# Attention scores as float32r row tiles of two heads, the shifted softmax as a second pass

## The diff under test

The scores' operands become float32r: q and k are held as two parts each, and three products are stacked, 48 rows. Two heads of a group lie at partitions 0 and 64 and go to TensorE as two row tiles. A batch is now two heads by 404 queries instead of one head by 808, so a unit has four batches of the same size as before; in a unit's second slot (of two) the whole of `weigh` lies between two batches, in its first a fill does. ScalarE writes the high part, VectorE the low one; GpSimd's splitting is gone. The layer norm input `h` has three buffers instead of two. The bound is gathered over all images and looked at once at the end; if it is too large, all images are computed again with the shift.

```diff
-KB = 6
+KB = 3
 KR = KB * HD
 KS = KR + 2
...
-Q_PARTS = (0, 0, 1, 1, 0, 2)
-K_PARTS = (0, 1, 0, 1, 2, 0)
+Q_PARTS = (0, 0, 1)
+K_PARTS = (0, 1, 0)
...
-        f = sb("f", [128, 2, NP])
-        r = sb("r", [128, 2, NP])
-        parts = sb("parts", [128, 2, 3, NP], BF16)
-
-        Qs = sb("Qs", [KS, 2, 4, NP], BF16)
-        Ks = sb("Ks", [KS, 2, 4, NP], BF16)
+        parts = sb("parts", [128, 2, 2, NP], F32R)
+
+        Qs = sb("Qs", [64 + KS, 2, 2, NP], F32R)
+        Ks = sb("Ks", [64 + KS, 2, 2, NP], F32R)
...
-        FILLS = {3: ("conv", 0), 6: ("proj", 0), 8: ("proj", 1), 9: ("conv", 1), 10: ("conv", 2), 11: ("proj", 2),
-                 12: ("conv", 3), 15: ("proj", 3), 16: ("conv", 4), 17: ("conv", 5), 20: ("conv", 6),
-                 21: ("x2T", 0), 22: ("x2T", 1), 23: ("x2T", 2), 25: ("x2T", 3), 27: ("logits", 0), 28: ("xnT", 0),
-                 29: ("logits", 1), 30: ("xnT", 1), 31: ("lT", 0), 32: ("xnT", 2), 33: ("lT", 1), 34: ("xnT", 3),
-                 36: ("qk", 0), 39: ("qk", 1), 42: ("qk", 2), 43: ("disp", 0), 45: ("qk", 3), 46: ("xt", 0),
-                 47: ("xt", 1), 49: ("qk", 4), 51: ("hidden", 0), 52: ("qk", 5), 53: ("cT", 0), 56: ("v", 0),
-                 59: ("cT", 1), 60: ("v", 1), 63: ("yt", 0), 64: ("bound", 0), 67: ("y", 0), 71: ("v", 2),
-                 72: ("y", 1), 76: ("y", 2), 79: ("v", 3), 83: ("y", 3)}
-        PREPARES = ("conv", "xnT", "qk", "v", "bound")
-        AT = {fill: quarter for quarter, fill in FILLS.items()}
-        a_order = [FILLS[q] for q in sorted(FILLS) if FILLS[q][0] in PREPARES]
-        c_order = [FILLS[q] for q in sorted(FILLS) if FILLS[q][0] not in PREPARES]
+        FILLS = {0: [("conv", 0)], 2: [("conv", 1)], 4: [("proj", 0)], 6: [("proj", 1)], 8: [("proj", 2)],
+                 9: [("proj", 3)], 10: [("conv", 2)], 12: [("conv", 3)], 13: [("x2T", 0)], 14: [("conv", 4)],
+                 15: [("x2T", 1)], 16: [("conv", 5)], 17: [("x2T", 2)], 18: [("conv", 6)], 19: [("x2T", 3)],
+                 20: [("logits", 0), ("xnT", 0)], 21: [("lT", 0), ("xnT", 1)], 22: [("logits", 1), ("xnT", 2)],
+                 23: [("lT", 1), ("xnT", 3)], 24: [("qk", 0)], 25: [("cT", 0)], 26: [("qk", 1)], 27: [("disp", 0)],
+                 28: [("qk", 2)], 29: [("xt", 0)], 30: [("qk", 3)], 31: [("xt", 1)], 32: [("qk", 4), ("hidden", 0)],
+                 33: [("cT", 1)], 34: [("qk", 5)], 35: [("yt", 0)], 36: [("v", 0)], 37: [("y", 0)],
+                 38: [("v", 1), ("y", 1)], 39: [("y", 2)], 40: [("v", 2)], 41: [("y", 3), ("v", 3)]}
...
+        def images(engine, step):
+
+            for i in range(-1, B + 1):
+                step(i, i < B - 1, 0 <= i < B, i > 0, False)
+            engine.wait_ge(flag_ready, 1)
+            with engine.If(engine.value_load(flag[0:1, 0:1]) > 0):
+                for i in range(B - 1, 2 * B + 1):
+                    step(i, i < 2 * B - 1, B <= i < 2 * B, i > B, True)
...
+            def load_group(g, buf, signal):

                 for first, dst, which in ((0, Qs, Q_PARTS), (D, Ks, K_PARTS)):
                     src = scr_parts[first:first + D].rearrange("(h d) s n -> d h s n", d=HD)
-                    for b, part in enumerate(which):
-                        sp.dma_start(dst[HD * b:HD * b + HD, half], src[:, 4 * g:4 * g + 4, part])\
-                            .then_inc(sem[signal], 16)
-
-            def load_shift(g, half):
-                sp.dma_start(Qs[KR:KS, half], scr_shift[:, 4 * g:4 * g + 4])\
-                    .then_inc(sem[f"shift_loaded_{g}"], 16)
-
-            def load_for_maxima(a, half):
+                    for r in range(2):
+                        for b, part in enumerate(which):
+                            at = 64 * r + HD * b
+                            sp.dma_start(dst[at:at + HD, buf].bitcast(F32), src[:, 4 * g + r:4 * g + 4:2, part])\
+                                .then_inc(sem[signal], 16)
...
-                elif kind == "bound":
-
-                    pe.wait_ge(sem["bound_chain"], upto("bound_chain", a, 1))
-                    for c in range(3):
-                        last = mm(bank[0:1, 128 * c:128 * c + 128], top[:, c, 0:1], ident[:], start=True, stop=True,
-                                  skip_group_check=True)
-                    last.then_inc(sem["a_filled"], 1)
...
-            def scores(b, unit, j, half):
+            def scores(b, unit, pair, hf, kr):
                 g, tile = divmod(unit, NT)
-                n = 4 * unit + j
-
-                pe.wait_ge(sem["exp_done"], upto("exp_done", b, n - 1))
-                if tile == 0 and j == 0:
+                m, buf = rows(tile), (b + g) % 2
+                if tile == 0 and pair == 0 and hf == 0:
                     pe.wait_ge(sem[f"group_loaded_{g}"], upto(f"group_loaded_{g}", b, 192))
-                    pe.wait_ge(sem[f"shift_loaded_{g}"], upto(f"shift_loaded_{g}", b, 16))
-                for hf in range(2):
-                    last = mm(ps_s[0:rows(tile), n % 2, hf, 0:HF],
-                              Ks[:, (half + g) % 2, j, TS * tile:TS * tile + rows(tile)],
-                              Qs[:, (half + g) % 2, j, hf * HF:hf * HF + HF], start=True, stop=True)
+                    if kr == KS:
+                        pe.wait_ge(ones_placed, 128)
+                        pe.wait_ge(sem[f"shift_loaded_{g}"], upto_shifted(f"shift_loaded_{g}", b, 32))
+
+                pe.wait_ge(sem["exp_done"], upto("exp_done", b, 4 * unit + 2 * pair + hf - 1))
+                for r in range(2):
+                    last = mm(ps_s[0:m, hf, r, 0:HF], Ks[64 * r:64 * r + kr, buf, pair, TS * tile:TS * tile + m],
+                              Qs[64 * r:64 * r + kr, buf, pair, hf * HF:hf * HF + HF], start=True, stop=True,
+                              tile_position=(64 * r, 0))
                 last.then_inc(sem["s_filled"], 1)

-            def weigh(b, unit, half, hf):
+            def weigh(b, unit):
...

                 g, tile = divmod(unit, NT)
...
+                pe.wait_ge(sem["exp_done"], upto("exp_done", b, 4 * unit + 4))
+                if unit == 0:
+                    pe.wait_ge(sem["a_drained"], upto("a_drained", b, a_nth["v", 3]))
+                for hf in range(2):
+                    if tile == 0:
+                        pe.wait_ge(sem["o_bcast"], upto("o_bcast", b, 2 * g - 1 + hf))
+                    for j in range(4):
+                        last = mm(ps_o[32 * j:32 * j + HD + 1, hf, 0:HF], v[0:m, b % 2, tile, 4 * g + j],
+                                  probs[0:m, (b + unit) % 2, j, hf * HF:hf * HF + HF],
+                                  start=(tile == 0), stop=(tile == NT - 1), tile_position=(0, 32 * j))
+                    last.then_inc(sem["pv_done"], 1)
...
-            def step(i, prep, att, fin, parity):
-                for q in range(4 * UNITS):
-                    unit, j = divmod(q, 4)
+            def bounds():
+
+                pe.wait_ge(bound_chain, 1)
+                pe.wait_ge(sem["a_drained"], upto("a_drained", B, 0))
+                for c in range(3):
+                    last = mm(ps_a[0:B, 128 * c:128 * c + 128], top[:, c, 0], ident[:], start=True, stop=True,
+                              skip_group_check=True)
+                last.then_inc(bound_filled, 1)
+                pe.wait_ge(bound_chain, 5)
+                mm(ps_a[0:1, 0:B], most[:], ident[0:B, 0:B], start=True, stop=True).then_inc(bound_filled, 1)
+
+            def step(i, prep, att, fin, shifted):
+                kr = KS if shifted else KR
+                for s in SLOT:
+                    unit, pair = divmod(s, 2)
+                    if prep and shifted and s == 2 * (UNITS - 1):
+                        maxima(i + 1)
                     if att and unit + 1 < UNITS:
-                        scores(i, unit + 1, j, parity)
-                    if prep and q == 4 * (UNITS - 1):
-                        pe.wait_ge(sem["flag_ready"], upto("flag_ready", i + 1, 1))
-                        pe.sem_inc(sem["flag_seen"], 1)
-                        with pe.If(pe.value_load(flag[0:1, 1 - parity:2 - parity]) > 0):
-                            maxima(i + 1, 1 - parity)
-                        with pe.Else():
-                            pe.sem_inc(sem["m_filled"], PER["m_filled"])
+                        scores(i, unit + 1, pair, 0, kr)
                     if prep and unit + 1 == UNITS:
-                        scores(i + 1, 0, j, 1 - parity)
-                    if att and j in (1, 2):
-                        weigh(i, unit, parity, j - 1)
-                    if q in FILLS:
-                        if FILLS[q][0] in PREPARES:
+                        scores(i + 1, 0, pair, 0, kr)
+                    if att and pair == 1:
+                        weigh(i, unit)
+                        if unit + 1 < UNITS:
+                            scores(i, unit + 1, pair, 1, kr)
+                    if prep and pair == 1 and unit + 1 == UNITS:
+                        scores(i + 1, 0, pair, 1, kr)
```

(169 more changed lines are left out.)

350 lines of the change are left out of this document (144 added, 206 removed).

## What the kernel has to compute

```python
qkv = x @ qkv_w.T + qkv_b
qkv = qkv.reshape(B, N, 3, NUM_HEADS, hd).transpose(2, 0, 3, 1, 4)   # 12 heads of 16
q, k, v = (qkv[0], qkv[1], qkv[2])
attn = jnp.einsum('bhnd,bhmd->bhnm', q, k) * scale
attn = jax.nn.softmax(attn, axis=-1)
out = jnp.einsum('bhnm,bhmd->bhnd', attn, v)
out = out.transpose(0, 2, 1, 3).reshape(B, N, C)
return out @ proj_w.T + proj_b
```

## The kernel as it stood

| | before |
|---|---|
| time, median of 3 | 3934.21 us (3931.55 to 3934.43) |
| the profiled execution | 3931.08 us, its span 3929.3 us |
| TensorE matmuls busy | 3825.9 us (97%) |
| TensorE weight loads busy (beside matmuls) | 2096.2 us (53%) |
| ScalarE busy | 2511.8 us (64%) |
| VectorE busy | 1868.5 us (48%) |
| GpSimd busy | 494.3 us (13%) |
| granted TensorE clock, mean | 0.98 of full speed |

### One profiled run, no edit

How to read it: one execution, slowest core, us unless ns; L and a number is a source line. 1 busy time by engine, 2 the same in 40 slices (tenths; PEclk the granted TensorE clock), 3 DMA queues, 4 the chain that set the end, 5 groups by cost and what they waited for, 6 DMA issues and landing times.

```text
span 3929.3 us, 65464 instructions
## 1 busy us (share of the span) xinstructions
PE 3825.9 (97%) x25984; PEld 2096.2 (53%) x25984; DVE 1868.5 (48%) x5500; ACT 2511.8 (64%) x3297; POOL 494.3 (13%) x357
## 2 busy tenths in 40 slices
PE   5999999999999999999999999999999999999996
PEld 3455555555555555555555555555555555555543
DVE  3345445545445545444545445544445544445533
ACT  0666667666667666667666666666666666666671
POOL 1110111110111110111110111110111110111100
PEclk6999999999999999999999999999999999999996
DMA  2323322323322323322323232323232323232320
GB/s 80 71 52 65 72 58 66 70 58 65 71 59 64 72 58 65 69 61 62 74 58 65 67 63 60 76 59 65 65 65 59 77 59 65 62 68 58 63 36 13
DMA packets 153540, 247.04 MB, mean 63 GB/s; under 512 B 24890, under 2 KB 127592, under 8 KB 153204
## 3 DMA queue, kind: packets, MB, share of 16 engines
q1 hardware_dynamic: 153204, 242.51, 29.7%
HBM read 163.01 MB, written 80.65 MB: 62 GB/s over the span
## 4 chain that ended last, share of the span: by engine, by line
PE 96%; DVE 1%; ACT 1%; SPq 1%; issue 0%; DMA 0%; POOL 0%; POOLq 0%; ACTq 0%; DVEq 0%
PE ps_o L474 27%; PE ps_s L458 27%; PE ps_a L354 8%; PE ps_a L373 8%; PE ps_c L399 4%; PE ps_a L357 4%; PE ps_a L387 4%; PE ps_c L445 3%; PE ps_c L412 2%; PE ps_c L432 2%; PE ps_c L406 2%; PE ps_a L366 1%; PE ps_c L422 1%; PE ps_c L416 1%; PE ps_c L427 1%; PE ps_c L442 1%
## 5 line engine op out<-in xcount | busy, mean ns | idle before, releaser
L545 ACT ACTIVATE probs<-ps_s 115x808 f32<-115x808 f32 (+1 forms) x2688 | 2201.2, 841 | 1089.2 <-PE ps_s L458 1076.7
L458 PE MATMUL ps_s<-Qs,Ks 98*115 98x404 bf16 (+1 forms) x5376 | 1361.0, 346 | 13.6 <-ACT probs L545 9.1
L474 PE MATMUL ps_o<-probs,v 115*17 115x404 f32 (+1 forms) x10752 | 1174.8, 509 | 0.9 <-ACT probs L545 0.9
L458 PEld LDWEIGHTS ps_s<-Qs,Ks 98*115 98x115 bf16 (+1 forms) x5376 | 590.6, 132 | 771.1 <-issue 470.7
L474 PEld LDWEIGHTS ps_o<-probs,v 115*17 115x17 f32 (+1 forms) x10752 | 178.4, 95 | 407.1 <-issue 378.1
L354 PE MATMUL ps_a<-w_conv_sb,xa_sb 128*108 128x192 f32 (+1 forms) x1792 | 339.3, 332 | 27.1 <-DVE h L664 18.5
L354 PEld LDWEIGHTS ps_a<-w_conv_sb,xa_sb 128*108 128x108 f32 (+1 forms) x1792 | 285.9, 170 | 100.2 <-DVE h L664 62.4
L373 PE MATMUL ps_a<-xnT,w_qk_sb 96*128 96x404 f32 x768 | 314.0, 532 | 4.1 <-ACT f L562 3.5
L1001 POOL TENSOR_TENSOR parts<-r,const 128x808 bf16<-128x808 f32 x96 | 168.4, 1755 | 1181.3 <-DVE r L682 1181.3
L678 DVE CAST parts<-f 128x404 bf16<-128x404 f32 x192 | 104.2, 543 | 413.0 <-ACT f L562 413.0
L562 ACT ACTIVATE f<-ps_a,b_qk_sb 128x404 f32<-128x404 f32 x192 | 114.0, 594 | 224.4 <-PE ps_a L373 224.2
(11 more groups left out here) (119 smaller groups left out, 3479.0 us busy)
## 6 DMA issues: line engine op xcount, KB each, us to landing
scr_parts<-parts SPq DMA_DIRECT2D x96, 606.0 KB, 2.9
Qs<-scr_parts SPq DMA_DIRECT2D x576, 101.0 KB, 3.6
Ks<-scr_parts SPq DMA_DIRECT2D x576, 101.0 KB, 4.9
xa_sb<-in_x SPq DMA_DIRECT2D x32, 756.0 KB, 4.6
out<-y SPq DMA_DIRECT2D x32, 486.0 KB
xb_sb<-in_x SPq DMA_DIRECT2D x64, 189.0 KB, 5.1
out<-y SPq DMA_DIRECT2D x32, 60.8 KB
scr_shift<-in_no_shift SPq DMA_DIRECT2D x32, 37.9 KB, 2.5
```

The lines of the kernel that those rows point to most:

```text
L458: last = mm(ps_s[0:rows(tile), n % 2, hf, 0:HF], Ks[:, (half + g) % 2, j, TS * tile:TS * tile + rows(tile)], Qs[:, (half + g) % 2, j, hf * ...
L474: last = mm(ps_o[32 * j:32 * j + HD + 1, hf, 0:HF], v[0:m, half, tile, 4 * g + j], probs[0:m, (half + unit) % 2, j, hf * HF:hf * HF + HF], ...
L545: nc.scalar.activation(probs[0:m, (half + unit) % 2, j].rearrange("p (a n) -> p a n", a=2), ps_s[0:m, n % 2, :, 0:HF], ACT.Exp).then_inc(s ...
```

## Timing with the edit

New time over old: 1.2401, so slower.

The changed kernel takes 4876.03 us (median of 4 runs, 4865.67 to 4909.67) against 3934.32 us beside it: a ratio of 1.2401, with a 95% interval of 1.2332 to 1.2469. It is 24% slower; 3470 us was forecast.

What follows compares the result with a forecast made beforehand. TensorE was taken to set the time (96% of the chain of waits): 3934 us less 443 us in the scores and 15 us for the bound's matmuls and the branch gives 3476, said as 3470 us, range 3340 to 3600.

Steps and rivals of the forecast that it cites:

- whatever TensorE sheds comes off the end: Whole kernel: time saved on TensorE shortens the run one for one, until ScalarE's 2511.8 us bind.
- float32r as slow as float32: Score matmuls: a batch costs 0.80 us, 1089 us more, about 5010 us; 0.12 together with half that rate.
- The pace of float32r and the two row tiles: Scores: float32r streams like bf16, two heads run at once; a batch falls from 0.395 to 0.23 us, 443 us less.
- a few waits: Scores: some waits for exponentials of 0.84 us may return, with ScalarE 72% busy; no size given.
- ScalarE isn't the limit: Exponentials: number and size stay; ScalarE's 2511.8 us are far from binding, it would be 72% busy.
- 0.12: Chance given to float32r at float32's pace (about 5010 us) and at half that rate (nearly no change) together.

## Looking back

### Why the prediction was wrong

**The main cause.** The score matmuls use 48 rows each instead of 98, and TensorE's granted clock falls from 0.98 to 0.788 of full speed. Of the 953 us by which the changed kernel's span is longer, 885 us are busy time lost to the half clock; TensorE's work, counted in us of full clock, became 335 us less, and its idle time 403 us more. That the rows are the cause is shown from both sides. The kernel before, with its score matmuls cut to 48 rows and nothing else edited, took 5333.9 us at a clock of 0.743, with TensorE busy for 98% of the span. The changed kernel, with the text rows loaded one image earlier, took 4520.3 us at 0.826; with 16 rows of zeros added to each of its score matmuls besides, which gave 64 rows, it took 4041.2 us at 0.939, with the same work and the same idle time to within 50 us.

**Which step failed.** The prediction took TensorE's time as a sum of durations read at full clock, and put the cost of a lower clock at nothing without a reason. It said that whatever TensorE sheds comes off the end. What was shed was also what kept the clock up between the small matmuls of the experts and the projections: in the changed kernel that stretch ran at a granted clock of 0.50 for 25 us on end, with TensorE always busy, and in it the weighted sums of a unit took 2.82 us instead of 1.48 us and two batches of scores 0.95 us instead of 0.56 us. None of the ways in which the forecast let the time get worse had this in it. The strongest rival that it named, float32r as slow as float32, gave 5010 us, near the measured 4876 us by chance: it did not happen.

**The pace of float32r and the two row tiles.** A batch is the scores of two heads for 404 queries (before: of one head for 808). That float32r streams about as fast as bf16 and that two heads run at once fits the trace: at full clock two adjacent batches take 0.56 us, against 0.73 us for the bf16 batches; without row tiles the two float32r matmuls of one batch took 0.41 us. The size was off. A batch was put at 0.23 us, with 0.20 to 0.27 us as bounds for that pace, and takes 0.28 us beside another and 0.37 us alone, where it took 0.365 and 0.44 us; so a batch gains 0.07 to 0.085 us, 2688 x that = 190 to 230 us in all, and not 443 us. What the prediction did not count came to its help: the weighted sums of a unit, issued in one piece, take 1.48 us where two pieces took 1.60 us, 672 x 0.12 = 81 us in all. Together that is most of the 335 us.

**Waits.** The prediction allowed for "a few waits" on the exponentials, and those are few indeed (38 us at the scores). The one that came was elsewhere. The text rows come behind the twelve loads of a head group, as before; but VectorE's program now needs them before it can finish the last image's attention output, and TensorE waited 238.9 us for that output, 8 us an image. With the text loaded one image earlier that wait was 42.0 us and the kernel 356 us faster (4520.3 against 4876.0 us): 191 us less idle time and 180 us less lost to the half clock. It is the second cause. That VectorE takes the statistics earlier is part of the change, and the prediction passed it over.

**What was right.** ScalarE isn't the limit (51% busy), and the exponentials keep their 0.84 us. GpSimd and VectorE have less to do (494 to 160 us and 1869 to 1756 us busy), which by itself brought nothing. One sum of the prediction is off: the chances of "same" and "slower", 0.03 and 0.08, make 0.11 and not 0.12.

**Gaps as the cause of the clock** fall as a full explanation. The Trainium skill, "TensorE: Matmul & The Clock Gate", in "Why this matters for your kernels", asks for no long idle gaps between bursts of matmuls. The gap of 5.45 us at the start of an image bears it out: the projection behind it took 2.88 instead of 1.56 us. But the kernel before with 48 rows has hardly a gap (TensorE 5237.5 us busy of 5332.1) and the lowest clock of all, so by these runs a TensorE that is never idle isn't enough.

**What stays open.** With 64 rows and the early text the kernel is still 2.5% slower than before. Against the kernel before its work in full clock is 274 us less; but it is idle for 327 us instead of 103, in several waits between the small matmuls, and loses 210 us instead of 45 to the half clock. Whether a better spread of the fills would close that was not tried. Nor does any run tell how the clock goes with other row counts: only 48, 64, 98 and 112 rows were run, and with row tiles only 48 and 64.

### What to carry to other kernels

Where TensorE is the limit, read the granted clock beside every saving. Busy time weighted with the clock tells whether a change saved work; idle time and the busy time lost to the half clock tell what it cost. The span times the mean clock hides this: it is 3851 us before and 3847 us after here, though 335 us of work went and 403 us of waits came. Where small matmuls lie next to the ones that are made thin, ask whether the clock may fall. Before giving up on a denser packing, try filling the contraction rows with zeros: here 16 zero rows cost no time in the matmuls and brought 479 us. And when a buffer is added, look whether the load into it was moved ahead too, and what stands first in the waiting engine's program.

### What the runs showed of the hardware

- The granted clock goes with the rows that matmuls use, not only with whether TensorE is busy: 98 to 48 rows in the scores alone, with as many matmuls in the same order, took the clock from 0.98 to 0.743 and the time from 3934 to 5334 us.
- Rows of zeros hold the clock too: 48 to 64 rows in row tiles took it from 0.826 to 0.939, and the time from 4520 to 4041 us.
- More work can be nearly free: 5376 further score matmuls left the time where it was (4880.6 against 4876.0 us), at a clock of 0.885 instead of 0.788.
- A pair of float32r row tiles of 48 or 64 rows and 404 columns takes 0.28 us at full clock beside another pair, 0.37 us alone; two float32r matmuls of 112 rows one after the other take 0.41 us beside another two.
- Fewer rows did not make a bf16 batch shorter: two matmuls of 404 columns take 0.48 us at full clock with 48 rows, alone, and 0.44 us with 98.
